# A two-layer graph network: most of the accumulators' start values copied during the feed-forward network, three buffers moved

**Trace summary.** The page is one execution under the profiler, slowest core; times in us unless marked ns, Lnnn a source line. Parts: engine busy times, 40 slices in busy tenths (PEclk is TensorE's granted clock), DMA queues, the critical chain, the costliest instruction groups (busy, mean ns, idle before and its releaser), DMA issues.

```text
span 1577.8 us, 29289 instructions
## 1 busy us (share of the span) xinstructions
PE 1429.1 (91%) x8963; PEld 842.8 (53%) x8963; DVE 966.5 (61%) x1838; ACT 756.4 (48%) x1574; POOL 762.3 (48%) x739
## 2 busy tenths in 40 slices
PE   7979999999999999789999997588888999899995
PEld 3447777777777777434444472244444444445553
DVE  7627988998889889844000041477777777763215
ACT  2327777777777777334001010355555555573312
POOL 2237777777777777230000001477777777710000
PEclk9979999999999999989999999799999999999997
DMA  5467777887788788602000012888888888821001
GB/s 179 126 184 223 228 216 226 230 236 226 210 227 224 226 230 229 227 1 71 0 0 0 0 54 61 225 254 242 238 233 236 236 237 238 233 64 54 0 0 65
DMA packets 144328, 252.01 MB, mean 160 GB/s; under 512 B 59979, under 2 KB 87056, under 8 KB 143630
## 3 DMA queue, kind: packets, MB, share of 16 engines
q0 software_dynamic: 53664, 178.40, 38.6%
q1 hardware_dynamic: 90142, 71.12, 16.1%
q10 hardware_dynamic: 368, 0.62, 0.1%
HBM read 233.95 MB, written 8.57 MB: 154 GB/s over the span
## 4 chain that ended last, share of the span: by engine, by line
PE 72%; DMA 16%; DVE 5%; issue 3%; ACT 2%; POOL 1%; SPq 0%; DVEq 0%; ACTq 0%; POOLq 0%
DMA gat<-xl_tab,src_idx 10%; PE ps L1643 9%; PE ps L1635 9%; PE ps L1603 8%; PE ps L1619 8%; PE ps L1450 5%; PE ps L1502 5%; PE ps L1473 5%; PE ps L1458 5%; PE ps L1437 4%; PE ps L1701 4%; PE ps L1681 4%; DMA rows<-x_tab,src_idx 4%; ACT eaT L744 1%; PE ps L1626 1%
## 5 line engine op out<-in xcount | busy, mean ns | idle before, releaser
L518 POOL DMA_INDIRECT gat<-xl_tab,src_idx x352 | 408.9, 1162 | 172.9 <-issue 54.9
L556 POOL DMA_INDIRECT rows<-x_tab,src_idx x313 | 296.8, 948 | 117.6 <-issue 60.5
L751 ACT ACTIVATE msg<-rows 128x512 f32 x352 | 209.6, 627 | 93.2 <-DVE rows L1246 62.3
L1246 DVE TENSOR_TENSOR rows<-rows,ps 128x512 f32<-128x512 f32 x313 | 206.4, 683 | 68.2 <-DMA rows<-x_tab,src_idx 56.7
L636 ACT ACTIVATE zr<-ps 128x512 f32<-128x512 f32 x352 | 199.7, 595 | 97.4 <-PE ps L1458 96.2
L1635 PE MATMUL ps<-We,eaT 64*128 64x512 f32 x626 | 177.8, 625 | 67.9 <-ACT eaT L744 61.0
L1094 DVE TENSOR_TENSOR gat<-gat 128x1024 f32<-128x1024 f32 x176 | 204.0, 1221 | 52.0 <-ACT gat L654 52.0
L1450 PE MATMUL ps<-ident_r,gat_r 128*128 128x128 f32 x1408 | 182.2, 249 | 34.8 <-DMA gat<-xl_tab,src_idx 33.2
L1450 PEld LDWEIGHTS ps<-ident_r,gat_r 128*128 128x128 f32 x1408 | 153.7, 146 | 64.0 <-DMA gat<-xl_tab,src_idx 30.4
L1643 PE MATMUL ps<-msg,onehot 128*64 128x256 f32 x1408 | 172.7, 386 | 0.4 <-ACT msg L751 0.4
L1458 PE MATMUL ps<-ot,xr_now 128*128 128x256 f32 x704 | 171.6, 326 | 0.1
(11 more groups left out here) (285 smaller groups left out, 1720.7 us busy)
## 6 DMA issues: line engine op xcount, KB each, us to landing
rel_all<-rel_tab SPq DMA_DIRECT2D x176, 128.0 KB
ea_g<-in_edge_attr_dram SPq DMA_DIRECT2D x156, 64.0 KB
gat<-xl_tab,src_idx POOLq DMA_INDIRECT x352, 4.2
rows<-x_tab,src_idx POOLq DMA_INDIRECT x313, 3.9
W_sb<-in_L_gnn_W_dram SPq DMA_DIRECT2D x4, 1024.0 KB, 13.3
W_sb<-in_L_gnn_W_dram SPq DMA_DIRECT2D x16, 256.0 KB, 5.3
pen<-pen_tab SPq DMA_DIRECT2D x176, 8.0 KB
xl_tab<-xl_sb SPq DMA_DIRECT2D x10, 264.0 KB, 2.1
```

The source lines that it names most:

```text
L518: g.indirect_dma_start(out=gat[:, ring_of(i, u), :], out_offset=None, in_=xl_tab[:, :], in_offset=bass.IndirectOffsetOnAxis(ap=src_idx[:, ...
L556: g.indirect_dma_start(out=rows2[:, t // 2 % RC, t % 2, :], out_offset=None, in_=x2_tab[:, :], in_offset=bass.IndirectOffsetOnAxis(ap=src_ ...
L751: a.activation(msg[:, g % MSG, k, :].unsqueeze(1), rows2[:, bass.ds(w, 1), k, :], ACT.Relu).then_inc(S["m2_ready"], 1)
L1246: v.tensor_tensor(here, here, ps[:, pr_bank[t % 4], :], ALU.add).then_inc(S["t_ready"], 1)
```

**Starting point.**

| what | value |
|---|---|
| time, median of 3 runs (lowest to highest) | 1588.57 us (1586.62 to 1589.49) |
| the profiled execution: its own time / span of its trace | 1579.59 us / 1577.8 us |
| busy share: TensorE / VectorE / ScalarE / GpSimd | 91% / 61% / 48% / 48% |
| share of the ending chain: PE / DMA / DVE | 72% / 16% / 5% |
| granted TensorE clock, mean | 0.969 |
| 840 to 960 us: TensorE busy, DMA share | 120.00 of 120 us, 0.07 |
| 980 to 1000 us: TensorE busy, granted clock, DMA share | 0.00 of 20 us, 0.52, 1.05 |

**Computes.**

```python
# first layer, with residuals and layer norms: attention over edges, then
h = gelu(layernorm(x) @ W1 + b1) @ W2 + b2
x = layernorm(x_in + x + h)
# second layer
msg  = relu(x[src] + edge_attr @ W_e + b_e)
aggr = segment_sum(msg, dst)
h = (1.0 + eps) * x + aggr
h = silu(bn(h @ V1 + c1)) @ V2 + c2
out = layernorm(x + silu(bn(h)))
```

**Patch.** Once tiles 0 to 7 are scaled, their rows are copied to `acc2` ahead of the loads of `We2` and of the edge features; tiles 8 and 9 follow where all ten stood. The third stretch of the network writes its activations to `hid2`, which takes only the first half of `hid`. `msg` moves to that first half, and `V1_sb` to where `rows` and `msg` lie; its load waits for the copies. ScalarE no longer waits for the copies before its first message; VectorE waits for all eight of them before its first addition to `acc2`.

```diff
--- before.py
+++ after.py
@@ -229,11 +229,12 @@
         assert rd[0] <= z_zr
         rows2 = view(z_hT, "rows2", [P, RC, 2, D])
         assert z_hT + RC * 2 * D * 4 <= z_xr + FC * F1 * 4
-        msg = view(z_zr + NT * D * 4, "msg", [P, MSG, 2, D])
-        assert MSG * 2 <= NT
+        msg = view(z_hid, "msg", [P, MSG, 2, D])
+        hid2 = view(z_hid, "hid2", [P, F1 // P, 2 * P])
         src_rows_i = view(z_gat + (F1 // P + 4) * D * 4, "src_rows_i", [P, 2, CE], I32)
         src_rows = view(z_gat + (F1 // P + 4) * D * 4 + 8 * CE, "src_rows", [P, 2, CE])
-        V1_sb = view(z_hid, "V1_sb", [P, FC, F2])
+        V1_sb = view(z_zr + NT * D * 4, "V1_sb", [P, FC, F2])
+        assert FC * F2 <= NT * D and MSG * 2 * D <= FC * F2
         V2_sb = view(z_hid + FC * F2 * 4, "V2_sb", [P, F2 // P, D])
         acc2 = view(z_hid + FC * F2 * 4, "acc2", [P, NW, SB])
         assert z_hid + FC * F2 * 4 + NW * SB * 4 <= 229344
@@ -390,7 +391,15 @@
                     sp.wait_ge(S["x2_ready"], t + 1)
                     sp.dma_start(x2_tab[t * P:(t + 1) * P, :], vrow[:, t % 4, :]).then_inc(x2_stored[t % 4], 16)
 
+            def by_window(t0, t1):
+                for b in range(2):
+                    for hh in range(2):
+                        sp.dma_start(acc2[b * WD:(b + 1) * WD, 2 * t0 + hh:2 * t1:2, :],
+                                     rows[hh * WD:(hh + 1) * WD, t0:t1, b * SB:(b + 1) * SB]).then_inc(S["acc2_in"], 16)
+
             store_table(0, NT - 2)
+            sp.wait_ge(S["scl_ready"], 1)
+            by_window(0, NT - 2)
             sp.wait_ge(S["f1_mm"], 3 * F1 // P)
             for half in range(2):
                 sp.dma_start(We2[half * ED:(half + 1) * ED, :], W_e[:, :]).then_inc(S["we_in"], 16)
@@ -404,19 +413,15 @@
                 else:
                     sp.dma_start(ea_g[0:E - c * CE, c % 4, 0:ED], ea[c * CE:E, :]).then_inc(ea_in[c % 4], 16)
 
-            def by_window(t0, t1):
-                for b in range(2):
-                    for hh in range(2):
-                        sp.dma_start(acc2[b * WD:(b + 1) * WD, 2 * t0 + hh:2 * t1:2, :],
-                                     rows[hh * WD:(hh + 1) * WD, t0:t1, b * SB:(b + 1) * SB]).then_inc(S["acc2_in"], 16)
-
             for G in range(4):
                 edge_features(G)
             store_table(NT - 2, NT)
             sp.wait_ge(S["scl_ready"], 3)
-            by_window(0, NT)
+            by_window(NT - 2, NT)
             for c in range(4, NC):
                 edge_features(c)
+                if c == 8:
+                    sp.wait_ge(S["acc2_in"], 8 * 16)
                 if c % 8 == 0 and c // 8 <= FC:
                     b = c // 8 - 1
                     sp.dma_start(V1_sb[:, b, :], V1[b * P:(b + 1) * P, :]).then_inc(S["v_in"], 16)
@@ -729,7 +734,7 @@
                     act.wait_ge(S["f2_mm"], 4 * ch)
                 for f in range(F1 // P):
                     act.wait_ge(S["f1_mm"], n + 1)
-                    a.activation(hid[:, f, 0:w], ps[:, f1_bank[n % 4], 0:w], ACT.Gelu,
+                    a.activation((hid if ch < 2 else hid2)[:, f, 0:w], ps[:, f1_bank[n % 4], 0:w], ACT.Gelu,
                                  bias=b1c[:, f:f + 1]).then_inc(S["hid_ready"], 1)
                     if EARLY + 2 + n < NT:
                         rows_out(EARLY + 2 + n)
@@ -750,7 +755,6 @@
                 need(act, S["ag2_done"], 2 * (g - MSG) + k + 1)
                 a.activation(msg[:, g % MSG, k, :].unsqueeze(1), rows2[:, bass.ds(w, 1), k, :], ACT.Relu).then_inc(S["m2_ready"], 1)
 
-            act.wait_ge(S["acc2_in"], 4 * 16)
             act.wait_ge(S["tab_ready"], 3)
             for g in range(NG):
                 w = act.value_load(place_i[0:1, g:g + 1], min_val=0, max_val=RC - 1)
@@ -1228,7 +1232,7 @@
                 if G:
                     dve.wait_ge(S["acc2_done"], G)
                 else:
-                    dve.wait_ge(S["acc2_in"], 4 * 16)
+                    dve.wait_ge(S["acc2_in"], 8 * 16)
                 v.tensor_tensor(acc2[:, bass.ds(w, 1), :], acc2[:, bass.ds(w, 1), :],
                                 ps[:, SUM_BANK[G % 3], 0:SB].unsqueeze(1), ALU.add).then_inc(S["acc2_done"], 1)
 
@@ -1616,7 +1620,7 @@
                     for f in range(F1 // P):
                         if t == 4 * ch:
                             pe.wait_ge(S["hid_ready"], ch * (F1 // P) + f + 1)
-                        m = tm.matmul(ps[0:r, 4 + t % 2, :], hid[:, f, (t - 4 * ch) * P:(t - 4 * ch) * P + r], W2_sb[:, f, :],
+                        m = tm.matmul(ps[0:r, 4 + t % 2, :], (hid if ch < 2 else hid2)[:, f, (t - 4 * ch) * P:(t - 4 * ch) * P + r], W2_sb[:, f, :],
                                       start=(f == 0), stop=(f == F1 // P - 1))
                     m.then_inc(S["f2_mm"], 1)
```

**Effect.** Faster: a run takes 0.9% less time than it did.

| | before | changed |
|---|---|---|
| median of 4 runs (lowest to highest) | 1588.02 us (1586.62 to 1589.49) | 1571.66 us (1568.81 to 1576.28) |
| ratio, 95% interval | | 0.991 (0.9884 to 0.9937) |
| span of the trace | 1577.8 us | 1567.0 us |

The account below looks back on a forecast made before the run. The message loop's start was bound by the accumulator copies, then by the first gather. Restarting 17 us earlier, less 1 to 2 us of gather lead, plus no half-clock restart, saves about 16 us: 1572.5 us, range 1567 to 1578.

Parts of the forecast that it names:

- The early copies are free: Network's end: eight tenths of the 2.6 MB moves from about 938, lands by about 955, costing no engine time.
- The first gather sets the restart: Message loop's start: gather issued about 978, landing 5 us later; TensorE resumes near 985 instead of 1001.9, 17 us earlier.
- TensorE need not restart at half clock: First projections of the message loop: after a shorter rest, eight matmuls take 1.99 us instead of 3.39.
- The credit of 1.4 us: Message loop's start: gain counted for eight matmuls at full instead of half clock, 1.99 us instead of 3.39.
- the sum: Whole kernel: earlier restart, less lead given back, plus no half-clock restart, about 16 us saved.
- One to two microseconds of the lead are given back: Message loop: ten gathers were in hand at the start before; now they run without the pause, losing 1 to 2 us.

**Why the prediction was right, and where it was not.**

**The cause.** The time fell from 1588.0 to 1571.7 us because eight tenths of the accumulators' start values no longer travel at the moment when the message loop starts. Before, 2.6 MB of copies were issued behind the last table store and landed 23 us later; ScalarE stood 27.1 us until they had landed, and the first gathers shared the DMA engines with them. With the copies early, but ScalarE's wait for them kept and `msg` and `V1_sb` in their old places, the kernel took 1574.9 us against 1587.9 (ratio 0.9897, interval 0.9857 to 0.9937): the gain of the whole change within the intervals, and its trace shows no wait for a copy. With ScalarE's wait taken out and the copies left late, it took 1585.3 us, 0.16% less than before and hardly to be told from it. So the move of the copies is the cause, and the wait that the change removes costs nothing measurable once they are moved.

How the gain splits between the wait and the load on the DMA engines is open. Four late copies of 2.1 MB together, which nobody waits for in the passage, left the changed kernel at 1577.4 us (issued by SyncE) and 1580.8 us (by ScalarE), ratios of 0.994 and 0.9955. Each interval overlaps that of the changed kernel (0.991), but the nine runs average 1578.7 us, against 1571.8 over sixteen runs of the kernels with early copies and no such load; and one pair of groups (eight projections, sixteen sums) after the restart 4.8 and 5.6 us of the gain were left, not 14.6. So the load alone undoes a part of the gain. But the kernel with all copies late and no wait of ScalarE has nearly the same load, and took 1585.3 us.

**The early copies are free: right.** The prediction let them run from about 938 to 955 beside the network. They ran from 942.6 to 955.8, or 940 to 953 without the 2.4 us by which this execution's network came later. The DMA share from 840 to 960 rose from 0.07 to 0.17, and TensorE was busy in 120.00 of the 120 us in both.

**The first gather sets the restart, near 985 instead of 1001.9: right, with two errors that cancel.** On the time of the kernel before, TensorE resumed at 985.2 (987.59 less 2.37). The gather was issued later than I put it (979.8, not 978): at 977.4 the last table store, which it waits for, had only been issued, and it took 2.1 us from its issue at 977.0 to land. And the gather came back sooner: 3.65 us from its issue to the first add, where I had taken 5. Beside the late copies it had taken 8.4 us.

**TensorE need not restart at half clock: wrong.** TensorE rested 8.9 us instead of 25.6, and the granted clock still fell to 0.50, the lower of its two levels (1.2 and 2.4 GHz):

```profile
981.00:984.00 3.00, 0.00 (x0) 0.00 (x0) 0.49 (x2) 0.00 (x0) 1.50 (x2) 0.91 0.89 192
984.00:987.00 3.00, 0.00 (x0) 0.00 (x0) 0.69 (x1) 0.35 (x1) 2.39 (x3) 0.50 0.87 228
987.00:990.00 3.00, 2.41 (x5) 1.49 (x6) 1.84 (x4) 1.72 (x4) 2.09 (x3) 0.50 0.82 241
990.00:993.00 3.00, 3.00 (x9) 0.92 (x8) 1.91 (x4) 1.34 (x3) 2.39 (x3) 0.50 0.76 219
993.00:996.00 3.00, 2.54 (x20) 1.32 (x18) 1.31 (x4) 0.63 (x2) 2.20 (x3) 0.88 0.72 205
996.00:1000.00 4.00, 4.00 (x26) 1.84 (x24) 2.95 (x8) 1.98 (x4) 2.98 (x4) 1.00 0.86 255
```

(Windows of the changed kernel: us, then busy us (x instructions) of PE, PEld, DVE, ACT and POOL, granted clock, DMA share, GB/s.) The eight projections took 4.87 us, longer than before the change (3.39), in part because they waited for tiles, and the first sums 2.53 instead of 1.88. The credit of 1.4 us that the sum took for a restart at full clock wasn't there. What it would have been worth is not shown: with products that kept TensorE busy and the clock at 1.00 through the passage, the projections also began 6.5 us later, and the kernel took 1570.5 us, the same within the intervals.

The Trainium skill's "TensorE: Matmul & The Clock Gate" (Part 1, What's actually happening) has an idle array fall to the lower level; the trace agrees, with 0.50 from 984 on, where TensorE had last worked at 978.7.

**One to two microseconds of the lead are given back: 3.5 in the trace, with the clock.** Measured from the network's end, 16.7 us were gained at the restart, 14.6 one pair of groups later and 13.2 at the loop's end. The 2.1 us of the first pair are the longer projections and sums just named, where the half clock and tiles that come one by one act together. The 1.4 us of the rest would fit the reason that I gave, gathers that run without a lead: the next stand after the restart ends with a gather of 6.54 us. But the four kernels with early copies and no added load (the changed one, the one with ScalarE's wait kept, and two with added products) had loops of 426.9 to 432.6 us, so 1.4 us of one trace settle nothing.

**The sum.** About 16 us were forecast, and 16.4 measured between the medians. The traces of passage and loop show 13.2. The interval of the ratio (10 to 18 us) holds both, so the close agreement is in part luck: the first layer, the same in all these kernels, alone ended between 973.5 and 986.1 us in the traces.

**What the sum left out.** It counted the late copies as a wait, and priced the first gather as if they had no other effect. That they also slow the gathers was implied by the gather's time, not said. It shows where the wait alone was taken out: in that trace the second gather still took 10 us, and of 12.1 us gained at the restart 6.3 were left one pair of groups later. The Trainium skill's "DMA: Bandwidth & Descriptors" (SWDGE vs HWDGE vs iDMA, Issuing engines are not separate DMA queues) says that DMAs of all issuing engines end on the same 16 DMA engines and interleave. The runs agree: within the intervals the extra copies cost alike from SyncE's and from ScalarE's queue (ratios of 0.994 and 0.9955, against 0.991 without them).

**What to carry to other kernels.**

A bulk copy at the seam of two stages can cost twice, as something to wait for and as load beside the next stage's first transfers. Here taking the wait away while the copy stayed gained 0.16%, and moving the copy into a stage without transfers gained 1.03% with the wait still in the program and 0.9% without it, which is the same within the intervals. Look for a stretch where the DMA share is near zero (0.07 here) and for room that a shorter last stretch of a stage leaves free, as the half-size activations did. And judge a gain at a restart by what is left at the end of the next loop: 16.7 us became 13.2.

**What the runs showed of the hardware.**

- The first gather of 128 rows took 3.65 us from its issue to its add with 0.5 MB of copies issued ahead of it, 8.4 us with 2.6 MB. Where 2.1 MB of copies were issued beside it and behind it, it took 4.4 us, and the second gather 9.0.
- Filling TensorE's rest with 7.9 us of products only put off the fall of the clock: it fell to 0.50 behind them, in a stretch with short waits between projections, and the sums took 3.68 us. With the products run on until the first four tiles had been added it stayed at 1.00.
- A product of 128 x 128 and 128 x 512 in f32 shows as two matmul records of 0.43 us each: 18 products gave 36 records in 15.62 us.
